# Long attention: factor rows by VectorE block transposes and POOL moves, and a third bank for transposed scores

**Profiler page.** One profiled execution on the slowest core, in us unless ns is written; L12 is line 12 of the kernel. 1 busy time (PEld: TensorE's weight loads), 2 busy tenths in 40 slices (PEclk: granted clock), 3 DMA queues, 4 the chain that ended last, 5 costly groups with the idle time before them and its releaser, 6 DMA issues.

```text
span 309.0 us, 8470 instructions
## 1 busy us (share of the span) xinstructions
PE 250.1 (81%) x3462; PEld 164.8 (53%) x3462; DVE 228.7 (74%) x544; ACT 190.5 (62%) x335; POOL 56.5 (18%) x182
## 2 busy tenths in 40 slices
PE   0158878696978898978999998859999999858855
PEld 0113332443635356866778887516667676635743
DVE  4896999897887999656666857686678787167854
ACT  3854989685563775545755741766888888802710
POOL 4123324080000020004000002313222222102002
PEclk9999979999999999999999999965999999977985
DMA  6999931437520497999300000000000000000001
GB/s 164 271 362 198 174 24 1 8 59 112 95 45 2 85 213 162 208 246 402 109 6 2 0 4 2 2 2 2 2 3 4 3 4 3 6 1 2 2 2 34
DMA packets 46017, 23.40 MB, mean 76 GB/s; under 512 B 41861, under 2 KB 43405, under 8 KB 44822
## 3 DMA queue, kind: packets, MB, share of 16 engines
q1 hardware_dynamic: 45975, 22.81, 35.2%
HBM read 16.06 MB, written 4.74 MB: 67 GB/s over the span
## 4 chain that ended last, share of the span: by engine, by line
PE 50%; DVE 32%; ACT 10%; issue 4%; POOL 3%; DMA 1%; DVEq 0%; ACTq 0%
PE PS L1257 45%; ACT big L468 6%; DVE big L935 3%; DVE sm L811 3%; DVE yq L944 3%; POOL rstd L373 2%; DVE w L1049 2%; DVE sm L1048 2%; PE PS L1385 1%; DVE tern L823 1%; DVE w L1053 1%; PE PS L1475 1%; DVE bn L737 1%; DMA x<-x_in 1%; DVE yq L883 1%
## 5 line engine op out<-in xcount | busy, mean ns | idle before, releaser
L1205 DVE TENSOR_REDUCE sm<-PS 128x1 f32<-128x512 f32 x64 | 42.6, 688 | 14.5 <-PE PS L1257 14.5
L373 POOL TENSOR_TENSOR rstd<-veps,mhalf 128x1 f32<-128x1 f32 x24 | 12.6, 552 | 121.3 <-DVE veps L746 121.3
L711 ACT ACTIVATE yq<-PS,sm 128x512 f32<-128x512 f32 x44 | 29.2, 686 | 7.6 <-PE PS L1257 7.3
L1257 PE MATMUL PS<-big,yq 96*128 96x512 f16 x64 | 27.1, 433 | 3.1 <-ACT yq L468 3.1
L468 ACT ACTIVATE big<-PS,cols,sm 128x512 f32<-128x512 f32 (+1 forms) x32 | 27.2, 889 | 3.3 <-PE PS L1257 3.1
L1257 PE MATMUL PS<-yq,big 99*128 99x128 f16 x256 | 26.4, 229 | 0.4 <-ACT w L711 0.4
L1257 PEld LDWEIGHTS PS<-yq,big 99*128 99x128 f16 x256 | 20.0, 102 | 10.3 <-issue 3.6
L1257 PE MATMUL PS<-yq,tern 128*128 128x512 f16 (+1 forms) x48 | 21.4, 445 | 2.6 <-issue 1.5
L874 DVE TENSOR_REDUCE sm<-big 128x1 f32<-128x512 f32 x32 | 20.6, 683 | 3.1 <-ACT big L468 2.2
L1257 PE MATMUL PS<-noff,tern 128*128 128x512 bf16 (+1 forms) x48 | 20.9, 435 | 0.0
L573 ACT COPY cx<-PS 128x512 f32<-128x512 f32 x15 | 8.7, 584 | 17.9 <-PE PS L1257 17.9
(11 more groups left out here) (287 smaller groups left out, 596.6 us busy)
## 6 DMA issues: line engine op xcount, KB each, us to landing
big<-yq SPq DMA_DIRECT2D x24, 256.0 KB, 5.0
cx<-ctx_in SPq DMA_DIRECT2D x8, 384.0 KB, 9.0
yq<-w_mix SPq DMA_DIRECT2D x1, 2304.0 KB, 10.4
w_mix<-w_in SPq DMA_DIRECT2D x1, 2048.0 KB
w_mix<-w_in SPq DMA_DIRECT2D x16, 128.0 KB, 2.9
w<-w_mix SPq DMA_DIRECT2D x1, 2048.0 KB, 8.6
wa<-wa_in SPq DMA_DIRECT2D x1, 1156.0 KB, 17.0
sa<-wx_in SPq DMA_DIRECT2D x1, 768.0 KB, 12.7
```

What stands on the lines that cost most here:

```text
L373: pool.tensor_tensor(rstd[:, t:t + 1], veps[:, t:t + 1], mhalf[:, t:t + 1], ALU.pow)\
L711: nc.scalar.activation(pt(i), PS[:, ST_BANK[i % 2], :], ACT.Exp, scale=s1(M_ES))\
L1205: V.tensor_reduce(s1(M_MX + i % 8), PS[:, S_BANK[i % 3], :], AX, ALU.max, negate=True)\
L1257: return nc.tensor.matmul(o, lhsT, rhs, start=start, stop=stop, **kw)
```

**Old kernel.**

| What | Value |
|---|---|
| median of 3 runs | 310.15 us |
| the profiled execution, its time | 310.82 us |
| its span in the trace | 309.0 us |
| TensorE busy (PE) | 250.1 us, 81% |
| VectorE busy (DVE) | 228.7 us, 74% |
| ScalarE busy (ACT) | 190.5 us, 62% |
| GpSimd busy (POOL) | 56.5 us, 18% |
| first to last start of the products of the factor rows | 207.4 to 265.1 us |

**Reference program.**

```python
def _L1_xattn_ref(query, key_value, Wq, bq, Wk, bk, Wv, bv, Wo, bo):
    q = (query @ Wq + bq).reshape(B, Nq, H, D).transpose(0, 2, 1, 3)
    k = (key_value @ Wk + bk).reshape(B, Nkv, H, D).transpose(0, 2, 1, 3)
    v = (key_value @ Wv + bv).reshape(B, Nkv, H, D).transpose(0, 2, 1, 3)
    attn = jnp.einsum('bhqd,bhkd->bhqk', q, k) * scale
    attn = jnp.clip(attn, -CLAMP, CLAMP)
    attn = jax.nn.softmax(attn, axis=-1)
    attn = jnp.where(jnp.any(jnp.isnan(attn)), jnp.asarray(1.0 / Nkv, attn.dtype), attn)
    x = jnp.einsum('bhqk,bhkd->bqhd', attn, v).reshape(B, Nq, Cq)
    return x @ Wo + bo
x = x + _L1_xattn_ref(_layernorm(x, axis=-1), ctx_768, ...)
```

**Patch.** The four products of a block and the copy on ScalarE are gone. POOL writes the three parts into a zeroed buffer, 32 columns to a tile; VectorE transposes it in blocks of 32 x 32 behind the second maximum of the next block; POOL moves the four pieces of rows, one to each 32 queries, into the operand. The buffers lie in the first 256 columns of `w1`. PSUM bank 7 becomes a third bank for transposed scores, which therefore wait for the exponential three tiles back and no longer two. In POOL's order the ones of the last values are set behind the first block's split, and their end is waited for ahead of the first block's moves.

```diff
-        S_BANK, ST_BANK, M_BANK, O_BANK = (0, 1, 2), (3, 4), 7, (5, 6)
+        S_BANK, ST_BANK, O_BANK = (0, 1, 2), (3, 4, 7), (5, 6)
-        mparts = sb("mparts", [128, 2, R, 3], f16)
+        mparts = w1[:, 0:128].bitcast(f16).rearrange("p (k r m) -> p k r m", k=2, r=R)
+        mrows = w1[:, 128:256].bitcast(f16).rearrange("p (k r q) -> p k r q", k=2, r=R)
@@ POOL
                 if b >= 2:
-                    pool.wait_ge(s["ls_rows_ps"], b - 1)
+                    pool.wait_ge(s["ls_rows_tp"], b - 1)
...
+            def maxima_rows(b):
+                pool.wait_ge(s["ls_rows_tp"], b + 1)
+                rows_of = lambda h: pool.tensor_copy(qe[96:99, :, b, 32 * h:32 * h + 32], mrows[32 * h:32 * h + 3, b % 2, :, :])
+                for h in range(3):
+                    link(rows_of(h))
+                rows_of(3).then_inc(s["ls_rows"], 1)
+                pool.wait_ge(s["ls_rows"], b + 1)
...
-            for b in range(2):
+            link(pool.memset(w1[:, 0:128], 0.0))
+            for b in range(B):
                 split_maximum(b)
-            denominator_ones(2)
-            for b in range(2, B):
-                split_maximum(b)
+                if b == 0:
+                    denominator_ones(2)
+                    pool.wait_ge(s["v_ones"], 5)
+                maxima_rows(b)
@@ ScalarE
-                    nc.scalar.activation(pt(i), PS[:, ST_BANK[i % 2], :], ACT.Exp, scale=s1(M_ES))\
+                    nc.scalar.activation(pt(i), PS[:, ST_BANK[i % 3], :], ACT.Exp, scale=s1(M_ES))\
                         .then_inc(s["lt_exp"], 1)
-                if r == ROWS_AT and 1 <= b <= B:
-                    act.wait_ge(s["ls_rows_ps"], b)
-                    nc.scalar.copy(qe[96:99, :, b - 1, :], PS[96:99, M_BANK, :].rearrange("p (r n) -> p r n", r=R))\
-                        .then_inc(s["ls_rows"], 1)
@@ VectorE, in long_maxima behind the maximum of tile r of block b
+                        if r == 1 and 1 <= b <= B:
+                            dve.wait_ge(s["ls_parts"], b)
+                            if b >= 3:
+                                dve.wait_ge(s["ls_rows"], b - 2)
+                            V.transpose(mrows[:, (b - 1) % 2, :, :].rearrange("p r q -> p (r q)"),
+                                        mparts[:, (b - 1) % 2, :, :].rearrange("p r m -> p (r m)")).then_inc(s["ls_rows_tp"], 1)
@@ TensorE
-            def maxima_rows(b):
-                pe.wait_ge(s["ls_parts"], b + 1)
-                if b >= 1:
-                    pe.wait_ge(s["ls_rows"], b)
-                for r in range(R):
-                    last = mm(PS[96:99, M_BANK, tile(r)], mparts[:, b % 2, r, :], identh[:, :])
-                last.then_inc(s["ls_rows_ps"], 1)
...
-                if i >= 2:
-                    pe.wait_ge(s["lt_exp"], i - 1)
+                if i >= 3:
+                    pe.wait_ge(s["lt_exp"], i - 2)
...
-                        last = mm(PS[:, ST_BANK[i % 2], tile(k)], kst[p0:p1, r, 512 * b + 128 * k:512 * b + 128 * k + 128],
+                        last = mm(PS[:, ST_BANK[i % 3], tile(k)], kst[p0:p1, r, 512 * b + 128 * k:512 * b + 128 * k + 128],
...
-                    if r == ROWS_AT and 1 <= b <= B:
-                        maxima_rows(b - 1)
```

More of the change, by code:

```diff
@@ L91, in perceiver @@
         ones = sb("ones", [128, 128])
-        identh = sb("identh", [128, 128], f16)
-        mparts = sb("mparts", [128, 2, R, 3], f16)
         mrest = sb("mrest", [128, 2, R])
@@ L193, in perceiver @@
                   ((11, 0), (12, 1), (13, 2), (14, 4), (15, 5)))
-        LAG_T, LAG_O, ROWS_AT = 8, 13, 2
+        LAG_T, LAG_O = 8, 13
         COLLECT_LAG = 4
@@ L260, in perceiver @@
                  "kp_ps", "kp_h", "kp_l", "vp_ps", "bound_in", "bound_ps", "scales_ok", "root_in", "root",
-                 "lq_ps", "lq_ev", "lq_low", "lq_e", "lq_e2", "key_ones", "ls_ps", "ls_max", "ls_parts", "ls_rows_ps", "ls_rows", "lt_raw", "lt_clipped",
+                 "lq_ps", "lq_ev", "lq_low", "lq_e", "lq_e2", "key_ones", "ls_ps", "ls_max", "ls_parts", "ls_rows_tp", "ls_rows", "lt_raw", "lt_clipped",
                  "lt_ps", "lt_exp", "lo_ps", "lo_cp", "lo_tp", "lo_norm", "lo_ev", "v_ones",
@@ L388, in _ @@
             pool.tensor_copy(identb[:, :], ident)
-            pool.tensor_copy(identh[:, :], ident)
             pool.tensor_copy(maskb[:, :, :], cst[:, C_MK0:C_MK0 + 256].rearrange("p (a b) -> p a b", a=2))\
@@ L1159, in clip_transposed @@
                 dve.wait_ge(s["lt_raw"], i + 1)
-                sc = PS[:, ST_BANK[i % 2], :]
+                sc = PS[:, ST_BANK[i % 3], :]
                 V.tensor_scalar(sc, sc, s1(M_LO), s1(M_HI), ALU.max, ALU.min).then_inc(s["lt_clipped"], 1)
```

**Predicted.** TensorE was taken to bound the long attention at 3.80 us a block; minus 0.26 and 0.12 gives 3.42, late rows make it 3.5 to 3.6, gaining 3.2 to 4.8 us over 16 blocks; forecast 306.8 us, between 304.2 and 309.8.

**Effect.** Faster: a run takes 1.6% less time than it did.

| | Before | After |
|---|---|---|
| median of 4 runs | 310.99 us | 305.53 us |
| the profiled execution: its time, its span | 310.82, 309.0 us | 306.32, 304.5 us |
| TensorE, VectorE busy | 250.1, 228.7 us | 242.4, 231.6 us |
| ScalarE, POOL busy | 190.5, 56.5 us | 179.7, 74.8 us |

The ratio of after to before is 0.9837 (95% interval 0.9804 to 0.9870): the change takes 1.6% off, about 5.1 us.

What follows compares the result with a forecast made beforehand.

Steps and rivals of the forecast that it cites:

- rows that come late: Long attention: factor rows come about 3.3 to 3.7 us after the maximum, TensorE wants them after about 3.5; some blocks stall.
- TensorE bounds the stretch: Steady part of the long attention: TensorE busy all 15.20 us of a four-block window, 3.80 us a block.
- The sum of the two terms: Each long attention block: products 0.26 us and the copy's hold-up 0.12 us come off TensorE's 3.80 us.
- The products cost 0.26 us a block: Four TensorE products forming the factor rows: next product starts 0.31 us after them, 0.24 us of the chain; 0.26 us taken off.
- 3.5 to 3.6 us a block after the change: Long attention: expected block time with some blocks stalled, 3.2 to 4.8 us gained over 16 blocks.
- The moves: POOL's four linked moves of factor rows: 0.3 to 0.4 us each, 1.2 to 1.6 us for four.
- the transpose: One VectorE block transpose added per block: by estimate 0.25 us, which still fits, 12.8 us per four blocks.
- 3.42 us: Long attention: what TensorE could need a block without products and copy hold-up, 6 us less over 16 blocks.
- The third bank helps: Transposed scores: a third bank takes away their wait for the exponential held up by ScalarE's copy, about 0.13 us of TensorE's time.
- The first and the last block lose 0.3 us each: Long attention's ends: first block, also waiting for memsets of the value ones, and last lose about 0.3 us each.

**Why the prediction was right.**

The forecast was 306.8 us with a range of 304.2 to 309.8; 305.53 us was measured. It took a TensorE bound stretch of 3.80 us a block, took 0.38 us off it, and gave 0.1 to 0.2 us back for rows that come late.

The main cause of the gain is that two limits of nearly the same rate fell together. In a quiet block (away from the collection of finished sums, which comes every fourth block) the kernel before took 3.70 us. TensorE's own work with the four products of the factor rows allows 3.57 us, measured with the products put back into the changed kernel. The cycle from transposed scores to exponentials through two banks, with ScalarE's copy in it, allows 3.56 us, measured with copy and two banks put back and the products left out. With both gone the block takes 3.16 us. Each limit alone costs about 0.4 us a block, and both together cost 0.54 us and not 0.81 us, so that either half taken off alone frees only 0.13 us. So either half alone gave almost nothing (309.63 us with the products, 309.85 us with copy and two banks, the kernel before at 310.13 us beside them), and both together gave 1.6%.

Point by point:

- **TensorE bounds the stretch.** Right, but not alone: the cycle through the copy stood 0.01 us behind it. The forecast saw that exponentials were held up by the copy and took that for 0.12 us a block, to be added to the products. Taken off while the products stay, it is that much (3.70 to 3.57 us). Once the products are gone it is 0.40 us, which the two transposed scores behind the copy spend waiting for exponentials. The sum of the two terms was forecast as 0.38 us and is 0.54 us (3.70 to 3.16 us): the products were sized too small.
- **The products cost 0.26 us a block.** Too small: the step that holds them is 0.41 us longer (0.86 for 0.45 us). The group itself takes 0.31 us to the start of the next product. The other 0.10 us is ahead of it: from the start of the transposed scores it is 0.32 us to the products, and without them 0.22 us to the scores. (The forecast also gave 0.24 us for the group from the chain of waits; asked for this stretch alone, the chain gives 0.32 us for the four.) The Trainium skill, "TensorE: Matmul & The Clock Gate", section "Back-to-back issue gap", gives about 81 ns for a product of 128 columns in a stream with weight loads, by estimate 0.32 us for four; the trace agrees for the group (0.31 us).
- **3.5 to 3.6 us a block after the change.** Right on average (14.03 us for four blocks, 3.51 us each), for a wrong reason. The step that failed is that rows which come late would stall TensorE. The moves were sized rightly (four in 1.32 us, forecast 1.2 to 1.6 us) and the transpose nearly (0.31 us, forecast 0.25 us), but the rows come about as TensorE reaches them: the wait in a quiet block was 0.07 us, and with two of the four moves left out four blocks still took 13.94 us. What the forecast had left out is VectorE around a collection: four quiet blocks would take 12.64 us, and of the other 1.39 us about 0.67 us is TensorE's work on the collected sums (0.50 and 0.17 us, start to next start) and most of the rest its waits for the collection (about 0.2 us) and for the normalisation (about 0.4 us). The block transpose stands ahead of that normalisation; set behind it, four blocks gained 0.10 us, as the rows then came late in that block. What would take away the rest of these waits wasn't tested. So the average came out by luck, in part: a quiet block fell to 3.16 us and not to 3.42 us, and the collections took 0.35 us a block where late rows were to take 0.1 to 0.2 us.
- **The third bank helps.** Only as the other way out of the same cycle: without the copy, two banks ran in 304.91 us and three in 305.53 us; with the copy, three banks ran in 305.90 us and two in 309.85 us. With the products gone, removing the copy or adding the bank is enough, and the change did both.
- **The first and the last block lose 0.3 us each.** The first lost more: the first transposed scores start 13.48 us after the first eviction of the long queries, and 12.93 us before the change. The last lost nothing: from the third turn of sums to the fourth it is 8.70 us for 8.89.

The block transpose that replaces the products handles 32 x 32 pieces, which is why four moves are needed behind it. The Trainium skill, "VectorE: DVE Perf Modes", section "The three transpose paths", says that VectorE's path transposes in 32 x 32 blocks only and gives 311 ns for 128 x 128 in bf16; the trace agrees with a median of 311 ns in float16.

**What to carry to other kernels.**

When an engine is busy all the time, look also for a cycle of buffers that runs at the same rate: two banks refilled only after a reader that has other work make such a cycle, and here it showed as 0.13 us a block beside the busy engine and as 0.40 us once that engine was relieved. A term that looks small in the trace can be small only while the other limit stands, so a change that relieves both should be tried whole, and each half alone may show almost nothing. Work moved to an engine with room in its busy share can still end up ahead of something that the bottleneck waits for: here the transpose held the normalisation up by 0.20 us at each collection, of which another order gave back 0.10 us.

**What the runs showed of the hardware.**

The time at which TensorE's granted clock rises early in the long attention differs between executions whose work up to there is much the same. Counted from the first eviction of the long queries, it left 0.50 in the half microsecond from 18.0 us in the changed kernel and from 20.0 us in the kernel that differs from it only by the bank. In the changed kernel the low clock then lasted longer in the self attention behind (6.14 us for 64 products, 5.16 us in the other kernel), so that this gave back about what the start had won (70.00 us for 71.02 in the long attention). Over the eight traces of this case the three in which the clock rose by 18.5 us took 5.57 to 6.14 us for these products, and the five in which it rose after 20.0 us took 4.82 to 5.40 us; why is not shown. A gain read from one profile in a stretch with a change of clock can be off by a microsecond for this reason; the steady stretch at a granted clock of 1.00 is the safer measure.
